# Local attention with its turns moved behind the division by four slots, and wide cross attention with a slot's matrix products in another order

## The chip, the cores and the metric

One core of a Trainium2 chip runs the whole program in one launch. The metric is the device time in microseconds. PE is TensorE, DVE is VectorE, ACT is ScalarE, POOL is GpSimd; all work from their own queues in program order and wait for each other by semaphores.

## The reference, cut to what matters

Four layers of cross attention and feed-forward work on x (8 batches of 256 tokens, 128 columns) with a context of 8 times 512 tokens. Two parts concern the change.

The feed-forward part of layer 0 holds a local attention, run twice (depth 0 and 1), with 8 heads of 64:

```python
qkv = shift_token(x) @ wqkv
q, k, v = to_heads(...)
q = l2norm(q) * qs
k = l2norm(k) * ksc
q, k = rotary_xpos(q, k)
o = local_attention(q, k, v)     # windows of 64, each sees itself and the one before
x = x + o @ wo
```

The cross attention of layer 3 has 16 heads of 64, 256 queries and 512 keys a batch: projections of queries, keys and values with biases, softmax(q k / 8 + mask) v, and a projection back to 128 columns.

## The kernel before

Both parts are software pipelines over slots. In each slot every engine runs its queue's share for several pairs of heads (or halves of a batch) at different stages. The order within a slot is written out by hand, engine by engine.

**Local attention** (`local_phase`, L1637 on; semaphores in `Bands`). A batch has four pairs of heads (`CHUNKS_L0F`), so four slots belong to a batch, 32 pairs in all, and slots run from -13. Work on the raw queries and keys goes by halves of a batch (tiles of 128 tokens, t = 0 and 1). The tuples at L1641 to L1642 say in which slot, counted from the batch's first pair, a step runs for each half: MAKE (PE projects into two banks, ACT copies them to `raw`), ROTATE (DVE: three products, L1881, L1885, L1886), MEASURE (sums of squares; POOL squares at L1668), JOIN (POOL adds, L1674), INVERT, DIVIDE (POOL, L1688), TURN (PE transposes eight blocks into the same two banks, L1742; ACT copies the keys out at L1829, DVE the queries at L1912), VALUE and OUT. MAKE and TURN share the banks `bankq` and `bankk`, so each waits (`free_qk`) until the copies of the last user are done. The copies of a turn wait, from the third batch on, until the scores of the batch two earlier are done (`a.scored`), since `qT` and `kT` have two places. The rotated data have two places as well, `m.h` and `m.o`, and the rotation waits for the turn of the batch two earlier. The scores of a pair are L1699, the largest entries L1868, the exponentials L1805, the normalization L1678 and L1680 (POOL), the transposes of the probabilities L1754, the weighing L1709.

A slot's residue is its number modulo four. TURN stands at -6 and -3: the first half's turn is in slots of residue 2, one slot after its division (-7), the second half's in residue 1, three slots after its division (-6). On POOL the division is the last step of a slot.

**Wide cross attention** (`wide_cross_phase`; semaphores in `Pairs`). A batch has eight pairs, 64 in all; slot u computes the scores of pair u, the projections of pair n = u + 2, the transposes (`turn`) of pair u - 1 and the weighing of pair u - 2. One bank, `G`, serves the key product (L2349), the query product (L2360), the four value products (L2368) and the output's projection (L2341), each behind the copy that empties it: keys ACT L2408, queries DVE L2473, values ACT L2419, output DVE L2463. Scores are L2315 (products on 64 rows, two heads side by side), the transposes L2328 into two half banks copied by ACT (L2399) and DVE (L2454), the weighing L2384 (products on 64 columns), its copy ACT L2433. DVE finds the largest entries (L2447), ACT takes the exponentials (L2392), DVE the reciprocals (L2485), POOL normalizes (L2307). Every eighth slot PE first projects a finished batch.

PE's order in a slot is: projection if due, key product, scores, query product, turn 0, values, turn 1, weighing. ACT's: copy of keys, exponentials of both heads for the first query tile, low half of turn 0, copy of values, third exponential, low half of turn 1, fourth exponential, copy of the weighed output.

Of the kernel before, what the change touches and what calls it, by code (L numbers as in the profile page):

```python
# [1636 lines left out]
def local_phase(nc, m, name, w, y, turn_cos, turn_sin, fetch=None):  # L1637
# [4 lines left out]
    INVERT, DIVIDE, TURN, VALUE, OUT = (-8,), (-7, -6), (-6, -3), (-3, -2), (8, 11)  # L1642
    with Phase(nc, name) as ph:
# [4 lines left out]
        rotating = [wide(r).rearrange("p (t a n) -> p t a n", t=QT, n=W) for r in (m.h, m.o)]  # L1648
# [10 lines left out]
        def _(pool):  # L1659
            pool.memset(m.prob[:, :, :, P:P + WIDE].rearrange("p u i n -> p (u i) n"), 0.0).then_inc(a.blanked, 1)  # L1660
            for j in a.slots:
# [21 lines left out]
                if at is not None:  # L1683
# [3 lines left out]
                    heads = rotating[b % 2][:, t].rearrange("p a (h d) -> p (a h) d", d=WIDE)  # L1687
# [3 lines left out]
        def _(pe):  # L1691
# [23 lines left out]
            for j in a.slots:  # L1715
# [19 lines left out]
                if at is not None:  # L1735
# [4 lines left out]
                    for n, bank in enumerate((bankq, bankk)):  # L1740
                        for c in range(CH):
                            last = pe.transpose(bank[:, c * P:(c + 1) * P], rotating[b % 2][:, t, n, c * P:(c + 1) * P],  # L1742
                                                m.k["ident"])
# [103 lines left out]
        def _(dve):  # L1847
            for j in a.slots:
# [23 lines left out]
                if turn is not None:  # L1872
                    b, t = turn
                    dve.wait_ge(a.taken_raw, nth(b, t))
                    if b >= 2:
                        dve.wait_ge(a.turned_qk, nth(b - 2, t))
                    qk, out, sw = by_head(m.raw[:, t]), by_head(rotating[b % 2][:, t]), by_head(swapped[:, t])
# [406 lines left out]
def wide_cross_phase(nc, m, w, fetch):  # L2284

    CH = CHUNKS_L3
    with Phase(nc, "L3x_attend") as ph:
# [23 lines left out]
        def _(pe):  # L2311
# [21 lines left out]
            for u in a.slots:  # L2333
                n = u + a.AHEAD
# [10 lines left out]
                if a.is_pair(n):  # L2345
                    b, c = a.where(n)
                    if free is not None:
                        pe.wait_ge(*free)
                    pe.matmul(G[:, :], w["wk"][:, c * P:(c + 1) * P], m.ctxT[:, b * SK:(b + 1) * SK], start=True,  # L2349
                              stop=True).then_inc(a.made_k, 1)  # L2350
                if a.is_pair(u):
                    pe.wait_ge(a.taken_k, u + 1)
                    pe.wait_ge(a.taken_q, u + 1)
                    for t in range(QT):
                        if u > 0:
                            pe.wait_ge(a.topped, 4 * (u - 1) + 2 * (t + 1))
                        scores(u, t)
                if a.is_pair(n):
                    pe.wait_ge(a.taken_k, n + 1)
                    pe.matmul(G[:, 0:S], w["wq"][:, c * P:(c + 1) * P], m.hT[:, b * S:(b + 1) * S], start=True,  # L2360
                              stop=True).then_inc(a.made_q, 1)
                if a.is_pair(u - 1):
                    turn(u - 1, 0)
                if a.is_pair(n):
                    pe.wait_ge(a.taken_q, n + 1)
                    for t in range(KT):
                        at = b * SK + t * P
                        last = pe.matmul(G[:, t * P:(t + 1) * P], m.ctxT[:, at:at + P], w["wv"][:, c * P:(c + 1) * P],  # L2368
                                         start=True, stop=True)
                    last.then_inc(a.made_v, 1)  # L2370
                    free = (a.taken_v, n + 1)
                if a.is_pair(u - 1):
                    turn(u - 1, 1)
                p = u - 2
                if a.is_pair(p):
# [10 lines left out]
                    last.then_inc(a.weighed, 1)  # L2386

        @ph.block.scalar
        def _(act):
# [11 lines left out]
            for u in a.slots:  # L2401
                n = u + a.AHEAD
# [7 lines left out]
                if a.is_pair(u):  # L2410
                    for h in range(2):
                        exponential(u, h, 0)
                if a.is_pair(u - 1):
                    take_low(u - 1, 0)
# [6 lines left out]
                if a.is_pair(u):  # L2421
                    exponential(u, 0, 1)
                if a.is_pair(u - 1):
                    take_low(u - 1, 1)
                if a.is_pair(u):
                    exponential(u, 1, 1)
                p = u - 2
                if a.is_pair(p):
                    b, c = a.where(p)
                    act.wait_ge(a.weighed, p + 1)  # L2430
                    if b >= 2:
                        act.wait_ge(a.projected, b - 1)
                    act.activation(m.oT[:, b % 2, c, :], m.pO[:, 0:S], ACT.Identity,  # L2433
                                   bias=w["bv"][:, c:c + 1]).then_inc(a.weighed_out, 1)

        @ph.block.vector
        def _(dve):
# [18 lines left out]
            for u in a.slots:  # L2456
                n = u + a.AHEAD
                b, c = a.where(u - 3)
# [6 lines left out]
                if a.is_pair(u):  # L2465
                    for h in range(2):
                        maximum(u, h, 0)
# [7 lines left out]
                if a.is_pair(u - 1):  # L2475
                    take_high(u - 1, 0)
                if a.is_pair(u):
                    for h in range(2):
                        maximum(u, h, 1)
                if a.is_pair(u - 1):  # L2480
                    take_high(u - 1, 1)
                if a.is_pair(u):
                    for h in range(2):
                        dve.wait_ge(a.exped, 4 * u + 3 + h)
# [621 lines left out]
```

## Time and profile before

| | us |
|---|---|
| three runs | 2673.09, 2673.17, 2660.75 |
| median | 2673.09 |
| profiled execution, time | 2667.24 |
| profiled execution, span | 2665.0 |

| engine | busy us in the span | share |
|---|---|---|
| PE | 2035.5 | 76% |
| DVE | 1487.6 | 56% |
| ACT | 1223.7 | 46% |
| POOL | 1110.8 | 42% |

The granted clock over the span is 0.87 of 2.4 GHz. Shares over the whole program are averages of stages with different limits, so the stages that the change touches are read one by one: with the busy times of single stretches of time first, then with the instructions in order of time. A row in order of time gives the start in us, the duration in us, the engine, the line of the kernel, the operation, what it writes and reads, how many instructions are merged, and in brackets the engine's idle time before it and what ended that.

### The profile page before, as it was taken

What the parts mean: (1) busy time and instruction counts of PE and PEld (TensorE: products, weight loads), DVE (VectorE), ACT (ScalarE), POOL (GpSimd) and SP (SyncE); (2) the same over time, 40 slices, a digit from 0 to 9 for tenths busy, and PEclk for the clock granted to TensorE, in tenths of its full rate; (3) what the DMA queues carried; (4) which work ended last, traced back from release to release, by engine and by line L of the source; (5) the groups of instructions that cost most, each with busy time, mean ns of one, the idle gap of its engine ahead of it and who ended that gap; (6) DMA issues with size and microseconds to landing.
All of it is one profiled execution on the core that took longest, in us unless ns stands there. A gap on an engine that the chain in (4) does not pass through costs nothing. (4 is left out here: it accounts for less than half of the span.)

```text
span 2665.0 us, 41995 instructions
## 1 busy us (share of the span) xinstructions
PE 2035.5 (76%) x14360; PEld 1261.7 (47%) x14361; DVE 1487.6 (56%) x3598; ACT 1223.7 (46%) x2857; POOL 1110.8 (42%) x1094
## 2 busy tenths in 40 slices
PE   2892578757875688868689749499999999559737
PEld 1441256524653233346457636256666666335425
DVE  5666676457655677543465434455555555567533
ACT  1562377426752376523234313266666666314412
POOL 2320686048821333143210044077767676335222
PEclk8896699878987699989789869699999999759958
DMA  5730000020000533011110022300000000034101
GB/s 143 85 39 6 0 1 1 1 96 1 1 1 11 114 44 47 6 44 55 57 54 1 1 73 64 108 1 1 1 1 1 1 1 1 1 37 50 15 26 61
DMA packets 80028, 83.65 MB, mean 31 GB/s; under 512 B 13984, under 2 KB 75168, under 8 KB 78912
## 3 DMA queue, kind: packets, MB, share of 16 engines
q1 hardware_dynamic: 67568, 59.76, 11.5%
q0 software_dynamic: 10528, 20.44, 2.3%
q8 instruction: 121, 1.98, 0.3%
q10 hardware_dynamic: 1728, 0.79, 0.2%
q14 instruction: 83, 0.68, 0.1%
HBM read 42.33 MB, written 19.05 MB: 23 GB/s over the span
## 5 line engine op out<-in xcount | busy, mean ns | idle before, releaser
L2307 POOL TENSOR_SCALAR L3x_prob<-L3x_prob,L3x_inverse 128x512 f32<-128x512 f32 x256 | 395.6, 1562 | 182.7 <-DVE L3x_inverse L2485 182.7
L2447 DVE CUSTOM_DVE_ANT_0 L3x_prob<-L3x_pS,L3x_mask_now 128x512 f32<-128x512 f32 x256 | 166.0, 686 | 147.3 <-PE L3x_pS L2315 147.3
L2392 ACT ACTIVATE L3x_prob<-L3x_prob,L3x_row_top 128x512 f32<-128x512 f32 x256 | 182.9, 715 | 73.0 <-DVE L3x_row_top L2447 73.0
L922 DVE TENSOR_REDUCE L1x_row_top<-L1x_pS 128x2 f32<-128x1024 f32 x128 | 155.1, 1223 | 61.0 <-PE L1x_pS L737 60.6
L866 ACT ACTIVATE L1x_prob_by_key<-L1x_pX 128x512 f32<-128x512 f32 x256 | 146.1, 597 | 89.0 <-PE L1x_pX L744 84.9
L2328 PE MATMUL L3x_pT<-const,L3x_prob 128*128 128x128 f32 x1024 | 137.3, 277 | 10.5 <-POOL L3x_prob L2307 10.5
L2315 PE MATMUL L3x_pS<-L3x_kT,L3x_qT 64*128 64x512 f32 x512 | 128.6, 621 | 0.0
L2384 PE MATMUL L3x_pO<-L3x_probT,L3x_v 128*64 128x256 f32 x1024 | 127.8, 393 | 0.7 <-ACT L3x_o_turned L2433 0.7
L2328 PEld LDWEIGHTS L3x_pT<-const,L3x_prob 128*128 128x128 f32 x1024 | 115.5, 142 | 24.7 <-POOL L3x_prob L2307 14.6
L1805 ACT ACTIVATE L0f_prob<-L0f_prob,L0f_row_top 128x128 f32<-128x128 f32 (+1 forms) x256 | 106.5, 421 | 38.4 <-DVE L0f_row_top L1868 38.0
L1731 PE MATMUL L0f_pG<-fw,hT 128*128 128x512 f32 x128 | 79.6, 754 | 41.2 <-DVE L0f_qT L1912 18.8
L744 PE MATMUL L1x_pX<-L1x_query_stack,L1x_key_stack 53*128 53x256 bf16 x512 | 99.2, 288 | 15.2 <-DMA L1x_key_stack<-key_mask 11.6
L2454 DVE COPY L3x_probT<-L3x_pT 128x512 f32<-128x512 f32 x128 | 88.5, 692 | 39.6 <-PE L3x_pT L2328 39.5
L737 PE MATMUL L1x_pS<-L1x_key_stack,L1x_query_stack 51*128 51x512 bf16 x256 | 100.1, 435 | 10.8 <-DMA L1x_key_stack<-key_mask 8.2
L922 DVE TENSOR_REDUCE L0x_row_top<-L0x_pS 128x2 f32<-128x1024 f32 x64 | 78.0, 1223 | 43.8 <-PE L0x_pS L737 43.1
L2807 ACT ACTIVATE L3f_prob_by_key<-L3f_pX 128x512 f32<-128x512 f32 x96 | 53.8, 595 | 104.8 <-PE L3f_pX L2681 102.3
L541 PE MATMUL W_pS<-const,xn 128*128 128x128 f32 x112 | 25.5, 422 | 99.0 <-DVE xn L429 99.0
L866 ACT ACTIVATE L0x_prob_by_key<-L0x_pX 128x512 f32<-128x512 f32 x128 | 73.2, 596 | 56.4 <-PE L0x_pX L744 55.8
L2384 PEld LDWEIGHTS L3x_pO<-L3x_probT,L3x_v 128*64 128x64 f32 x1024 | 69.4, 139 | 41.3 <-issue 14.3
L752 PE MATMUL L1x_pO<-L1x_prob_by_key,L1x_value_ones 128*9 128x256 f32 x1024 | 82.8, 398 | 1.1 <-ACT xn L860 1.1
L2315 PEld LDWEIGHTS L3x_pS<-L3x_kT,L3x_qT 64*128 64x128 f32 x512 | 44.5, 188 | 79.3 <-issue 79.3
L1868 DVE CUSTOM_DVE_ANT_0 L0f_prob<-L0f_pS,fw 128x128 f32<-128x128 f32 (+1 forms) x256 | 67.2, 318 | 22.7 <-PE L0f_pS L1699 22.7
(515 smaller groups left out, 5303.4 us busy)
## 6 DMA issues: line engine op xcount, KB each, us to landing
L0x_key_stack<-xw SPq DMA_DIRECT2D x48, 128.0 KB
L1x_key_stack<-xw SPq DMA_DIRECT2D x96, 64.0 KB
L3f_stacks<-L3f_qk_part SPq DMA_DIRECT2D x96, 64.0 KB
fw<-in_f_L3f SPq DMA_DIRECT2D x1, 4483.5 KB
fw<-in_f_L1f POOLq DMA_DIRECT2D x1, 4359.0 KB
fw<-in_f_L0f POOLq DMA_DIRECT2D x1, 3890.0 KB
fw<-in_f_L2f SPq DMA_DIRECT2D x1, 3460.0 KB, 10.9
L0x_query_stack<-xw SPq DMA_DIRECT2D x42, 64.0 KB
```

What stands on the lines that cost most here:

```text
L737: return pe.matmul(m.pS[:, j % 2, t * SK:(t + 1) * SK], m.qS[at:at + rows, b % 3, a.chunk(h), t * P:(t + 1) * P], m.kS[at:at + rows, b % 3 ...
L744: return pe.matmul(m.pX[:, c // 2, c % 2 * S:(c % 2 + 1) * S], m.kS[at:at + rows, b % 3, a.chunk(h), c * P:(c + 1) * P], m.qS[at:at + rows ...
L866: act.activation(m.prob[:, n % 8, 2 * half:2 * half + 2, :], m.pX[:, half, :].rearrange("p (c n) -> p c n", n=S), ACT.Exp).then_inc(a.expe ...
L922: dve.tensor_reduce(m.top[:, g % 3, at:at + 2], m.pS[:, j % 2, :].rearrange("p (t k) -> p t k", k=SK), AX_X, ALU.max, negate=True).then_in ...
L1805: act.activation(prob(j)[:, i, part], prob(j)[:, i, part], ACT.Exp, scale=-1.0, bias=m.top[:, j % 3, i, t:t + 1], accum_out=m.total[:, j % ...
L2307: pool.tensor_scalar(prob(u, h, t), prob(u, h, t), m.inverse[:, u % 2, h, t:t + 1], None, ALU.mult).then_inc(a.normed, 1)
L2315: last = pe.matmul(m.pS[:, 2 * t + h, :], m.qT[at:at + WIDE, u % 3, t * P:(t + 1) * P], m.kT[at:at + WIDE, u % 3, :], start=True, stop=True)
L2328: last = pe.transpose(m.pT[:, half, (c * QT + t) * P:(c * QT + t + 1) * P], prob(u, h, t)[:, at:at + P], m.k["ident"])
L2384: last = pe.matmul(m.pO[at:at + WIDE, 0:S], m.v[:, p % 5, t, at:at + WIDE], probT(p, h)[:, t, :], start=t == 0, stop=t == KT - 1)
L2392: act.activation(prob(u, h, t), prob(u, h, t), ACT.Exp, scale=-1.0, bias=m.top[:, u % 2, h, t:t + 1], accum_out=m.total[:, u % 2, h, t:t + ...
L2447: dve.tensor_tensor_reduce(prob(u, h, t), m.pS[:, 2 * t + h, :], m.mask_now[:, b % 2, :], -1.0, 3.0e38, ALU.add, ALU.min, accum_out=m.top[ ...
L2454: dve.tensor_copy(probT(u, h)[:, 2:4, :], turned_half(1)).then_inc(a.high_copied, 1)
```

## The change

In the local attention TURN becomes (-3, -2): both halves are turned four slots after their division. The rotated data get a third place, `m.sel`, and all places are counted modulo three. The rotation waits for the turn of the batch three earlier.

```diff
-    INVERT, DIVIDE, TURN, VALUE, OUT = (-8,), (-7, -6), (-6, -3), (-3, -2), (8, 11)
+    INVERT, DIVIDE, TURN, VALUE, OUT = (-8,), (-7, -6), (-3, -2), (-3, -2), (8, 11)
-        rotating = [wide(r)... for r in (m.h, m.o)]
+        rotating = [wide(r)... for r in (m.h, m.o, m.sel)]
-                    here = rotating[b % 2][:, t]
+                    here = rotating[b % 3][:, t]
-                    if b >= 2:
-                        dve.wait_ge(a.turned_qk, nth(b - 2, t))
+                    if b >= 3:
+                        dve.wait_ge(a.turned_qk, nth(b - 3, t))
```

In the wide cross attention the same instructions stand in another order within a slot.

```diff
 PE, in a slot u (n = u + 2, p = u - 2)
+  scores(u, 0), scores(u, 1)
   projection of a finished batch, if due
+  weighing of p
   key product of n
-  scores(u, 0), scores(u, 1)
-  query product of n
   turn(u - 1, 0)
-  value products of n
+  query product of n
   turn(u - 1, 1)
-  weighing of p
+  value products of n
 ACT
+  exponential(u, 0, 0), exponential(u, 1, 0), exponential(u, 0, 1)
+  copy of the weighed output of p
+  exponential(u, 1, 1)
   copy of the keys of n
-  exponential(u, 0, 0), exponential(u, 1, 0)
-  take_low(u - 1, 0)
+  take_low(u - 1, 0), take_low(u - 1, 1)
   copy of the values of n
-  exponential(u, 0, 1)
-  take_low(u - 1, 1)
-  exponential(u, 1, 1)
-  copy of the weighed output of p
 DVE
+  the four largest-entry passes of u
   addition of a projected batch, if due
-  maximum(u, 0, 0), maximum(u, 1, 0)
-  copy of the queries of n
-  take_high(u - 1, 0)
-  maximum(u, 0, 1), maximum(u, 1, 1)
-  take_high(u - 1, 1)
   the two reciprocals of u
+  take_high(u - 1, 0)
+  copy of the queries of n
+  take_high(u - 1, 1)
```

The waits in front of each of these steps stay as they were. POOL's order is the same.

## Rows read from the trace of the kernel before

**Rows 1.** Busy time by stretch, first local phase: length, then each engine, clock, DMA.
```profile
261.35:477.40 216.05, 163.59 (x1126) 108.34 (x1128) 144.91 (x428) 128.32 (x407) 150.97 (x109) 0.87 0.01 3
261.80:314.99 53.19, 29.51 (x56) 11.80 (x57) 33.77 (x31) 13.65 (x27) 29.09 (x12) 0.65 0.03 8
314.99:432.06 117.07, 91.99 (x657) 63.62 (x656) 86.80 (x264) 78.55 (x248) 99.85 (x69) 0.91 0.00 1
390.69:394.78 4.09, 4.09 (x38) 2.94 (x36) 4.05 (x16) 3.76 (x14) 3.48 (x3) 1.00 0.02 4
394.78:403.41 8.63, 5.80 (x39) 4.52 (x37) 4.98 (x14) 2.54 (x11) 8.63 (x6) 0.80 0.00 0
```

**Rows 2.** Order of time, local attention, slots of residue 2 and 3.
```profile
395.94 2.34 POOL L1688 TENSOR_TENSOR o<-o,L0f_inv_norm 128x1024 f32<-128x1024 f32 x1
396.45 0.68 DVE L1912 COPY L0f_qT<-L0f_pG 128x512 f32<-128x512 f32 x1
...
398.43 1.92 PE L1742 MATMUL L0f_pG<-const,o 128*128 128x128 f32 x8 [2.83 <-POOL o L1688]
...
404.35 0.69 DVE L1912 COPY L0f_qT<-L0f_pG 128x512 f32<-128x512 f32 x1 [4.59 <-PE L0f_pS L1699]
...
405.09 1.12 PE L1731 MATMUL L0f_pG<-fw,hT 128*128 128x512 f32 x2 [0.86 <-DVE L0f_qT L1912]
```

**Rows 3.** Order of time, local attention, before the first scores.
```profile
306.27 2.82 DVE L1886 TENSOR_TENSOR key_mask<-L0f_raw,xw 128x512 f32<-128x512 f32 x1
...
309.75 1.97 PE L1742 MATMUL L0f_pG<-const,o 128*128 128x128 f32 x8 [6.75 <-DVE L0f_qT L1912]
```

**Rows 4.** Order of time, wide cross attention, one regular slot.
```profile
2006.10 1.99 PE L2315 MATMUL L3x_pS<-L3x_kT,L3x_qT 64*128 64x512 f32 x8
2006.20 0.69 ACT L2408 ACTIVATE L3x_kT<-L3x_pG,xw 128x512 f32<-128x512 f32 x1 [0.57 <-PE L3x_pG L2349]
...
2008.01 0.72 ACT L2392 ACTIVATE L3x_prob<-L3x_prob,L3x_row_top 128x512 f32<-128x512 f32 x1 [1.11 <-DVE L3x_row_top L2447]
...
2008.02 0.70 PE L2360 MATMUL L3x_pG<-hT,xw 128*128 128x256 f32 x2
...
2008.55 1.04 PE L2328 MATMUL L3x_pT<-const,L3x_prob 128*128 128x128 f32 x8
...
2008.75 0.48 DVE L2473 TENSOR_SCALAR L3x_qT<-L3x_pG,xw 128x256 f32<-128x256 f32 x1 [0.17 <-PE L3x_pG L2360]
...
2009.42 1.06 PE L2368 MATMUL L3x_pG<-xw,ctxT 128*128 128x128 f32 x8
...
2010.37 1.09 PE L2328 MATMUL L3x_pT<-const,L3x_prob 128*128 128x128 f32 x8
...
2011.39 1.95 PE L2384 MATMUL L3x_pO<-L3x_probT,L3x_v 128*64 128x256 f32 x16
...
2011.72 0.58 ACT L2399 ACTIVATE L3x_probT<-L3x_pT 128x512 f32<-128x512 f32 x1
...
2012.20 0.71 ACT L2392 ACTIVATE L3x_prob<-L3x_prob,L3x_row_top 128x512 f32<-128x512 f32 x1
2012.35 6.18 POOL L2307 TENSOR_SCALAR L3x_prob<-L3x_prob,L3x_inverse 128x512 f32<-128x512 f32 x4 [2.04 <-DVE L3x_inverse L2485]
...
2013.26 1.12 PE L2349 MATMUL L3x_pG<-ctxT,xw 128*128 128x512 f32 x2
2013.38 0.47 ACT L2433 ACTIVATE L3x_o_turned<-L3x_pO,xw 128x256 f32<-128x256 f32 x1 [0.38 <-PE L3x_pO L2384]
```

**Rows 5.** Busy time by stretch, wide cross attention: three slots, and the tail.
```profile
2006.10:2014.32 8.22, 8.22 (x53) 5.07 (x53) 4.59 (x13) 5.65 (x13) 6.18 (x5) 1.00 0.01 3
1886.02:1894.14 8.12, 8.12 (x53) 5.05 (x52) 4.54 (x13) 5.65 (x13) 1.91 (x2) 1.00 0.00 0
1872.75:1886.02 13.27, 12.09 (x85) 8.72 (x84) 5.01 (x14) 5.64 (x13) 10.38 (x7) 1.00 0.01 2
2264.60:2306.88 42.28, 33.26 (x211) 21.46 (x210) 14.60 (x40) 16.96 (x39) 22.75 (x15) 0.88 0.00 1
```

More of the change, by code:

```diff
@@ L1741, in _ @@
                         for c in range(CH):
-                            last = pe.transpose(bank[:, c * P:(c + 1) * P], rotating[b % 2][:, t, n, c * P:(c + 1) * P],
+                            last = pe.transpose(bank[:, c * P:(c + 1) * P], rotating[b % 3][:, t, n, c * P:(c + 1) * P],
                                                 m.k["ident"])
@@ L2333, in _ @@
             for u in a.slots:
-                n = u + a.AHEAD
+                n, p = u + a.AHEAD, u - 2
+                if a.is_pair(u):
+                    pe.wait_ge(a.taken_k, u + 1)
+                    pe.wait_ge(a.taken_q, u + 1)
+                    for t in range(QT):
+                        if u > 0:
+                            pe.wait_ge(a.topped, 4 * (u - 1) + 2 * (t + 1))
+                        scores(u, t)
                 b, c = a.where(u - 3)
@@ L2344, in _ @@
                     free = (a.added, b + 1)
[L2345 to L2374, printed above, removed]
                 if a.is_pair(p):
@@ L2386, in _ @@
                     last.then_inc(a.weighed, 1)
+                if a.is_pair(n):
+                    b, c = a.where(n)
+                    if free is not None:
+                        pe.wait_ge(*free)
+                    pe.matmul(G[:, :], w["wk"][:, c * P:(c + 1) * P], m.ctxT[:, b * SK:(b + 1) * SK], start=True,
+                              stop=True).then_inc(a.made_k, 1)
+                if a.is_pair(u - 1):
+                    turn(u - 1, 0)
+                if a.is_pair(n):
+                    pe.wait_ge(a.taken_k, n + 1)
+                    pe.matmul(G[:, 0:S], w["wq"][:, c * P:(c + 1) * P], m.hT[:, b * S:(b + 1) * S], start=True,
+                              stop=True).then_inc(a.made_q, 1)
+                if a.is_pair(u - 1):
+                    turn(u - 1, 1)
+                if a.is_pair(n):
+                    pe.wait_ge(a.taken_q, n + 1)
+                    for t in range(KT):
+                        at = b * SK + t * P
+                        last = pe.matmul(G[:, t * P:(t + 1) * P], m.ctxT[:, at:at + P], w["wv"][:, c * P:(c + 1) * P],
+                                         start=True, stop=True)
+                    last.then_inc(a.made_v, 1)
+                    free = (a.taken_v, n + 1)
         @ph.block.scalar
@@ L2401, in _ @@
             for u in a.slots:
-                n = u + a.AHEAD
+                n, p = u + a.AHEAD, u - 2
+                if a.is_pair(u):
+                    for h in range(2):
+                        exponential(u, h, 0)
+                    exponential(u, 0, 1)
+                if a.is_pair(p):
+                    b, c = a.where(p)
+                    act.wait_ge(a.weighed, p + 1)
+                    if b >= 2:
+                        act.wait_ge(a.projected, b - 1)
+                    act.activation(m.oT[:, b % 2, c, :], m.pO[:, 0:S], ACT.Identity,
+                                   bias=w["bv"][:, c:c + 1]).then_inc(a.weighed_out, 1)
+                if a.is_pair(u):
+                    exponential(u, 1, 1)
                 if a.is_pair(n):
@@ L2457, in _ @@
                 n = u + a.AHEAD
+                if a.is_pair(u):
+                    for t in range(QT):
+                        for h in range(2):
+                            maximum(u, h, t)
                 b, c = a.where(u - 3)
```

34 lines of the change are left out of this document (8 added, 26 removed).

## The prediction

> **What bounds the kernel now.** I read the busy time of the stretches first, because the change touches three of them: two local attention phases of 216.05 us each and the wide cross attention. In a local phase [rows 1] there are three parts: 53.19 us before the first scores, 117.07 us for the scores of five batches while later batches are still being made, and a light rest. In the 117.07 us PE is busy for 91.99, DVE 86.80, ACT 78.55 and POOL 99.85: nobody is full, so chains of waits set the time, with POOL nearest to a bound (17.2 us idle). The slots show where: the one of 4.09 us and the one of 8.63 us hold the same kinds and numbers of products. The long one is a slot 2 (counting slots within a batch of four), POOL is busy through all of it, and the granted clock falls to 0.80.
>
> The order of time [rows 2] says why; this stands once in every batch. In slot 2 PE turns the first half of a batch that POOL divides at the end of slot 1. DVE is done with the previous turned bank at 397.13 (396.45 + 0.68), POOL with the division at 398.28, and PE starts at 398.43 after 2.83 us idle, at half the clock. Then DVE's copy out of that bank waits 4.59 us for the scores of slot 3, since it overwrites queries that these still read, and PE's next projection waits 0.86 us for the copy. Before the first scores the same copy stands behind a rotation on DVE, and PE idles 6.75 us [rows 3].
>
> The wide phase is another case. A regular slot lasts 8.22 us and PE is busy in all of it; POOL's four normalizations fill 6.18 us and end just as the second turn begins (2012.35 + 6.18 = 2018.53 = 2010.31 + 8.22, against a turn at 2010.37) [rows 4, 5]. In the slot after a projection, where POOL is early, the length is 8.12. So PE's own stream is 8.12 and POOL adds 0.1. A slot with a projection lasts 13.27.
>
> **Local attention, part by part.** Nothing is added or dropped: 16 turns a phase, their copies, rotations and divisions stay. The first half's turn moves three slots later, the second half's one; each falls into a slot that held a turn before (slots 1 and 2), apart from the ends. A third buffer lets the rotation write while two batches wait to be turned.
> - POOL's division then lies four slots ahead of its turn: PE's wait on it goes. What is late next is the copy of the turn of slot 1, which DVE reaches after its rotation, at 397.13. PE can start about 397.2 rather than 398.43, 1.2 us sooner, and with the clock still high it needs 4.09 us for the slot plus 1.6 of wait: 5.7 instead of 8.63, 2.9 saved.
> - The copy no longer meets scores that it would overwrite (those are done two slots earlier): the 4.59 of DVE and ACT and the 0.86 of PE go. Together 3.8 us a batch on PE's path.
> - That is more than POOL has to give. Its work is 99.85 in the five batches and would be the bound; with 1 us a batch that it can't fill (it waits for rotations and raw values at the start) they take 99.85 + 5 = 105, so 12 saved. The bounds: 17 (POOL never idle) and 2 (below).
> - Before the first scores: the copy behind the rotation stops holding up two projections. Redone with the same durations, DVE finishes its third pair of rotations some 5.5 us sooner, and the scores start by as much. Bounds 2 and 8. Each queue keeps its other instructions in order; a turn later at the other end costs 0.9, in light slots.
>
> Sum of a phase 5.5 + 12 - 0.9, about 17; two phases 34.
>
> The port is the doubt. A rotation's product of 0.68 us took 2.82 against POOL's addition [rows 3], and most rotations in the five batches already run stretched. The Trainium skill (SBUF — State Buffer, "Who interferes with whom") says that a DVE instruction with two SBUF inputs and a GpSimd one that reads SBUF lock each other out for a whole instruction. The row agrees: this speaks against a change that keeps POOL busier, and is the first rival below.
>
> **Wide cross attention, part by part.** No instruction changes. On PE the scores come first, then the projection if there is one, then the weighing of two slots back, and after it key product, turn 0, query product, turn 1, values. PE's costs, start to start [rows 4]: scores 1.92, weighing 1.87, key product 1.06 (0.96 if no change of array shape follows: the query product with half the columns takes 0.53, plus 0.43), query product 0.53 (0.43 in a full-array run), a turn or the values 0.87, and 0.10 more where the shape changes after it. The order before changes shape four times a slot, the new one three times (to rows, to columns, to full). New: 1.92 + 1.87 + 0.96 + 0.87 + 0.43 + 0.87 + 0.97 = 7.89 us. The step from row tiles to column tiles has no row; the nearest are changes that cost 0.1 to 0.2. I take 0.2, with bounds of 0 and 0.7, what all four changes of today's slot cost together. The skill's page TensorEngine Tiling (Key Properties) says that every change of tiling mode drains the engine; by that the new change isn't free, and 7.89 holds no gain for it.
>
> The gain is not reached, since a wait is added. The query product follows ACT's copy of the keys, which now stands behind four exponentials and the copy of the weighed output; behind PE's wait stand turn 1, the values and the next scores. ACT's first exponential starts 1.91 after the scores; four of 0.72 follow; the output's copy lasts 0.47 and occupies ACT for some 0.35 (a copy of 0.58 lets the next start after 0.48); the keys' copy ends 0.69 later: 1.91 + 2.88 + 0.35 + 0.69 = 5.83. From the end of a copy to the first product that waited are 0.19 (2008.75 + 0.48 to 2009.42). So the query product starts at 6.02, not 5.62, and the slot is 6.02 + 0.43 + 0.87 + 0.97 = 8.29. With the output's copy at 0.26 to 0.47 it is 8.2 to 8.4. POOL starts 4.7 after the scores rather than 6.25 and ends at 2.6 of the next slot, against a turn at 4.8: out of the way.
>
> The projection stood between the weighing and the next keys and waited for a copy on each side: 13.27 - 8.22 = 5.05, of which 32 products like those of a turn (0.109) are 3.5 and the rest 1.55 is waiting. Now the output's copy is a slot old and the weighing covers DVE's addition: 3.5 remain. DVE's reciprocals stand behind that addition, which POOL's slack hides. A batch: 13.27 + 8.12 + 6 x 8.22 = 70.7 before, 8 x 8.29 + 3.4 = 69.7 after: 1 us, seven times. The tail from the 61st pair, 42.28 [rows 5], has POOL in the path of two slots. After: 8.3 + 6.8 (no products for new pairs), then 4.7 + 6.2 of POOL, 2 for turn and copies, 2 weighing, 0.6 copy, 3.9 projection, 0.5 addition = 35. That is 7 us. The start gains 2: the third key product (1.06, double at half clock) no longer stands ahead of the first scores. Sum 7 + 7 + 2 = 16.
>
> **How the numbers follow.** The profiled execution has a span of 2665.0 and a time of 2667.2 us; 2667.2 - 34 - 16 = 2617, and I forecast 2616. The median of the runs before, 2673.1, lies 6 us above that execution and the lowest run 6.5 below it; the forecast is that of an execution like the profiled one. A difference of 0.5%, 13 us, is about what a measurement can tell from no change.
> - **Forecast**, chance 0.54: 2600 to 2634.
> - **DVE and POOL block each other**, 0.18. If the rotations slide under POOL's long operations, three products take 6 to 7 us instead of about 4.2, twice a batch: 4 to 5 us more on DVE's 17.4, whose chain with the copy behind it then takes 22 or more against today's 23.4. The five batches save 2 to 5 us instead of 12: 2616 + 2 x 8 = 2632 to 2640. For it: [rows 3]; against: POOL's order within a batch doesn't change.
> - **ACT isn't late in the wide phase**, 0.15: 7.89 a slot, 58 x 0.40 = 23 less, 2593. For it speaks only that 0.3 to 0.4 us of chain are worked out, not seen.
> - **The two cancel or don't act**, 0.08: the first rival, and a regrouping that buys nothing because the step from row to column tiles takes 0.3 to 0.6 more than I put, which delays the weighing, the output's copy, and so the keys' copy. 58 x 0.45 = 26 given back: 2640 + 26 = 2666, no change.
> - **Slower**, 0.05: that same step, at its place between scores and weighing. It is on PE's path and, through the output's copy on ACT, on the other one too. Slower begins where it eats 50 us in 64 slots, 0.8 us a slot more; at 1.1 us the time is 2616 + 70 = 2686. Against it: all four changes of today's slot together don't cost that much.
>
> Range: from the third case's 2593 with a little room to the first rival's end with 12 us for a larger step: 2588 to 2652; it leaves out the last two cases and a few hundredths. Faster by over 0.5%: 0.54 + 0.18 + 0.15 = 0.87; within: 0.08; slower: 0.05.
>
> **What would show it.** Right: in the local phases no wait of the turn on POOL's division and none of the turned copies on the scores; PE's wait in slot 2 on DVE's copy; about 21 us a batch with POOL busy for over 19 of it; first scores 5 us sooner. In the wide phase slots of 8.2 to 8.4, PE waiting for the keys' copy, 11.8 for a slot with a projection, no PE wait on POOL. Wrong: rotations' products of 2 us and more in most slots, a batch of over 23; a gap of over 0.4 between scores and weighing; granted clock below 1.00 in regular wide slots.

## The result, and the profile after

The changed kernel takes 2635.3 us (median of 4 runs, 2632.56 to 2636.86) beside 2673.13 us of the kernel before (4 runs on the same chip, 2660.75 to 2675.59). The ratio is 0.9867, interval 0.9848 to 0.9887: faster by 38 us, where 51 were forecast (2667.2 to 2616). The forecast was made for an execution like the profiled one; from profiled execution to profiled execution (2667.24 to 2634.28) the gain is 33 us. The median lies in the forecast range, 1.3 us above the end of the likeliest case and inside the first rival's 2632 to 2640. The span of the profiled execution fell from 2665.0 to 2632.4, by 32.6.

I cut both traces at the same events: a local phase from GpSimd's fill of L1660 to the last residual addition of L1919, the wide phase from its first key product to its last addition. (A local phase before lasts 224.2 us so measured; the 216.05 of [rows 1] and of the prediction's first sentence stopped ahead of its last outputs. No term of the sum rests on it.) "Rest" is what follows the five batches.

| stretch, us | before | after | saved | forecast |
|---|---|---|---|---|
| local phase 1, to the first scores | 53.64 | 49.54 | 4.1 | 5.5 |
| local phase 1, five batches | 117.07 | 108.78 | 8.3 | 12 |
| local phase 1, rest | 53.51 | 55.80 | -2.3 | -0.9 |
| local phase 2, the same three | 53.46, 117.03, 53.50 | 49.48, 111.86, 53.04 | 4.0, 5.2, 0.5 | 5.5, 12, -0.9 |
| wide phase | 595.91 | 579.49 | 16.4 | 16 |
| all else in the span | | | -3.5 | 0 |

The wide phase came out as worked out; the local phases gave 10.1 and 9.6 us instead of 17 each. The busy time by stretch, of the changed kernel, answers to [rows 1 and 5]: in order the lead, the five batches and one slot of phase 1, the five batches of phase 2, and the wide phase. The columns are those of [rows 1].

```profile
263.53:313.07 49.54, 26.35 (x49) 10.72 (x49) 34.05 (x30) 13.04 (x26) 29.75 (x13) 0.72 0.03 9
313.07:421.85 108.78, 88.49 (x657) 60.33 (x656) 93.70 (x264) 78.98 (x248) 97.94 (x66) 0.94 0.00 1
387.86:398.41 10.55, 6.13 (x38) 4.54 (x36) 9.05 (x17) 3.94 (x14) 9.24 (x6) 0.68 0.00 0
589.78:701.64 111.86, 90.49 (x657) 61.46 (x656) 94.86 (x263) 78.64 (x248) 100.49 (x68) 0.92 0.01 1
1695.94:2275.43 579.49, 565.00 (x3584) 357.07 (x3584) 307.52 (x841) 357.02 (x833) 400.12 (x264) 0.99 0.02 9
```

In the five batches VectorE (third engine column) is busy for 93.70 us where it was 86.80 [rows 1], with the same 264 instructions: some of them became longer. Nobody is full: 10.8 of 108.78 are idle on POOL, where the prediction allowed 5. And one slot of 10.55 us stands at a clock of 0.68, longer than the 8.63 of [rows 1].

The waits of that stretch, of the kernel before (columns: engine, line, whom it waited for, us in total, times, longest):

```profile
DVE L0f_qT L1912 <- PE L0f_pS L1699: 23.4, 5, 5.8
ACT L0f_prob L1805 <- DVE L0f_row_top L1868: 14.1, 7, 2.7
PE L0f_pG L1742 <- POOL h L1688: 10.3, 3, 4.4
PE L0f_pG L1742 <- POOL o L1688: 5.8, 2, 3.0
PE L0f_pG L1731 <- DVE L0f_qT L1912: 3.5, 4, 0.9
```

And of the changed kernel:

```profile
ACT L0f_prob L1805 <- DVE L0f_row_top L1868: 24.7, 15, 4.9
PE L0f_pG L1742 <- DVE L0f_qT L1912: 12.5, 5, 4.4
```

The waits that were to go are gone: the turn on the division (16.1 us in five times), the copy on the scores (23.4), the projection on the copy (3.5). In their place PE's turn waits 12.5 us for DVE's copy of the queries, and ACT's exponentials wait 10.6 us more for the row tops (the largest entries): both times for DVE. What DVE does then stands in the order of time of the slot of 10.55 us:

```profile
386.16 1.22 DVE L1881 TENSOR_TENSOR h<-L0f_raw,xw 128x1024 f32<-128x1024 f32 x1
386.26 2.88 POOL L1688 TENSOR_TENSOR sel<-sel,L0f_inv_norm 128x1024 f32<-128x1024 f32 x1
387.31 2.38 DVE L1885 TENSOR_TENSOR key_mask<-L0f_raw,xw 128x512 f32<-128x512 f32 x1
389.11 2.78 POOL L1674 TENSOR_TENSOR h<-h,key_mask 128x1024 f32<-128x1024 f32 x1
389.61 2.82 DVE L1886 TENSOR_TENSOR key_mask<-L0f_raw,xw 128x512 f32<-128x512 f32 x1
392.36 0.68 DVE L1912 COPY L0f_qT<-L0f_pG 128x512 f32<-128x512 f32 x1
393.09 1.97 PE L1742 MATMUL L0f_pG<-const,o 128*128 128x128 f32 x8 [4.42 <-DVE L0f_qT L1912]
393.80 0.40 ACT L1805 ACTIVATE L0f_prob<-L0f_prob,L0f_row_top 128x128 f32<-128x128 f32 x1 [4.93 <-DVE L0f_row_top L1868]
```

A rotation (L1881, L1885, L1886) of 1.22 + 0.68 + 0.68 = 2.6 us when undisturbed takes 6.4 here. The two engines go by turns: GpSimd's division ends at 389.14 and the product behind it 0.55 later; its addition ends at 391.89, the next product 0.54 later. GpSimd loses too, 2.88 for a division of 1.90. That is the first rival as the prediction wrote it ("three products take 6 to 7 us"), but it is one rotation of the ten in the five batches, and the rival had put two in every batch; two more met GpSimd's squares and lost 2.38 us on one product. All ten together take 42.2 us of DVE, 38.1 before. The Trainium skill (SBUF — State Buffer, "Who interferes with whom") says that the port pair that VectorE and GpSimd share is an exclusive lock, and that the order in which two instructions were issued decides who blocks. The trace agrees: each product ends about its own length behind GpSimd's end.

Before the first scores the wait on that copy did not go either. It stands at another turn, the second of the first batch, and is longer: 8.57 us for the 6.75 of [rows 3]. The copy it waits for stands behind a rotation that met GpSimd's long operations and took 6.2 us (300.22 to 306.43).

```profile
307.21 1.97 PE L1742 MATMUL L0f_pG<-const,h 128*128 128x128 f32 x8 [8.57 <-DVE L0f_qT L1912]
```

The wide phase, order of time of one regular slot, beside [rows 4]:

```profile
2223.74 1.99 PE L2315 MATMUL L3x_pS<-L3x_kT,L3x_qT 64*128 64x512 f32 x8
2225.65 0.72 ACT L2391 ACTIVATE L3x_prob<-L3x_prob,L3x_row_top 128x512 f32<-128x512 f32 x1 [1.21 <-DVE L3x_row_top L2443]
2225.66 1.95 PE L2361 MATMUL L3x_pO<-L3x_probT,L3x_v 128*64 128x256 f32 x16
...
2227.53 1.13 PE L2368 MATMUL L3x_pG<-ctxT,xw 128*128 128x512 f32 x2
2227.78 0.45 ACT L2411 ACTIVATE L3x_o_turned<-L3x_pO,xw 128x256 f32<-128x256 f32 x1
2228.14 0.71 ACT L2391 ACTIVATE L3x_prob<-L3x_prob,L3x_row_top 128x512 f32<-128x512 f32 x1
2228.50 1.04 PE L2328 MATMUL L3x_pT<-const,L3x_prob 128*128 128x128 f32 x8
2228.84 0.67 ACT L2420 ACTIVATE L3x_kT<-L3x_pG,xw 128x512 f32<-128x512 f32 x1
2229.57 0.70 PE L2374 MATMUL L3x_pG<-hT,xw 128*128 128x256 f32 x2
2230.14 1.07 PE L2328 MATMUL L3x_pT<-const,L3x_prob 128*128 128x128 f32 x8
2231.04 1.06 PE L2382 MATMUL L3x_pG<-xw,ctxT 128*128 128x128 f32 x8
2232.03 1.99 PE L2315 MATMUL L3x_pS<-L3x_kT,L3x_qT 64*128 64x512 f32 x8
```

ACT runs from 2225.65 without a gap: three exponentials, the output's copy (0.36 to the next start), the fourth exponential, the keys' copy up to 2229.51. The query product starts 5.83 us after the scores, where 6.02 was worked out; from it to the next scores it takes 2.46 (0.57 + 0.90 + 0.99), where 2.27 was. The slot is 8.29, as worked out, but by luck: two errors of 0.19 cancel. Most of the first comes from a row read wrongly. The product follows the end of the copy by 0.06 us (2229.51 to 2229.57), not by 0.19; the 0.19 was taken from values at 2009.42, which stand 0.87 behind turn 0 (2008.55) in [rows 4] and so at PE's own pace, not behind a wait. And between scores and weighing PE takes 1.92, as it did from the scores to whatever followed before [rows 4].

### The profile page after: what moved, and what is told of

It reads as the page before. It is cut to its first block and busy times, and to the rows that moved or that the text cites. A ratio compares the mean times of both kernels' runs of the same rounds, so it can differ in the third digit from the quotient of the medians.

```text
span 2632.4 us, 41990 instructions
## 1 busy us (share of the span) xinstructions
PE 2032.3 (77%) x14361; PEld 1262.8 (48%) x14361; DVE 1511.9 (57%) x3598; ACT 1217.9 (46%) x2857; POOL 1113.7 (42%) x1094
## 3 DMA queue, kind: packets, MB, share of 16 engines
q1 hardware_dynamic: 67568, 59.76, 11.6%
## 5 line engine op out<-in xcount | busy, mean ns | idle before, releaser
L922 DVE TENSOR_REDUCE L0x_row_top<-L0x_pS 128x2 f32<-128x1024 f32 x64 | 78.0, 1222 | 44.2 <-PE L0x_pS L737 43.5
L2398 ACT ACTIVATE L3x_probT<-L3x_pT 128x512 f32<-128x512 f32 x128 | 75.5, 590 | 52.0 <-PE L3x_pT L2328 51.9
```

The source lines that it names most:

```text
L922: dve.tensor_reduce(m.top[:, g % 3, at:at + 2], m.pS[:, j % 2, :].rearrange("p (t k) -> p t k", k=SK), AX_X, ALU.max, negate=True).then_in ...
```

## The experiments

They look at three questions: do the two parts add up, what holds the local phases, and is the wide slot set by ACT's chain. The five batches of the local phases are given as phase 1 and phase 2.

**The local part alone.** The kernel before the first five hunks of the diff.

> The changed local attention alone, with the wide cross attention as before. If the two parts don't meet (they are separate phases with a barrier between), this saves what the two local phases show in the trace of the whole change, 224.2 to 214.1 and 224.0 to 214.4 us: 2673 - 20 = 2653 us. If the local part owed some of its gain to the other part or to other places of the program, it comes out over 5 us from that.

2646.8 us (2639.7 to 2651.84) against 2671.93, ratio 0.9916, interval 0.9887 to 0.9945. The local phases last 214.20 and 209.35 us, 10.0 and 14.6 less, and the wide one 596.50, as before. The sum of 24.7 is less than 34: the miss is in the local part and needs no wide part. The time lies 6.2 us below the 2653 expected, more than the 5 that were named as a limit. In the phases the difference is one thing: phase 2 is 5 us shorter than in the whole changed kernel, with the same code. The last run comes back to it.

**The wide part alone.** The kernel before with the remaining hunks.

> The regrouped wide cross attention alone, the local attention as before. In the trace of the whole change this phase went from 595.9 to 579.5 us: 2673 - 16 = 2657 us, slots of 8.29. The two gains of this run and of the local part alone then add up to that of the whole change (38 by the medians, 36 by the phases).

2653.58 (2645.43 to 2664.02), ratio 0.9935, interval 0.9916 to 0.9954. The wide phase lasts 584.44, its slots 8.29 and those with a projection 11.95; the local ones 224.19 and 223.99, as before. The wide part alone so gives 11.5 us of the 16.4. Its regular slots are the same; the first scores (14.04 us after the start, for 13.09), the first two slots (10.04 and 9.18 us) and the end (21.47 for 19.83 from the last scores) are longer, the first two slots at a granted clock of 0.72 for 0.93 and the last stretch at 0.95 for 1.00. In their phases the two parts give 24.7 + 11.5 = 36.2, together 36.1. That this fits so well is luck: alone the local part gave 5.0 more than in the whole and the wide part 4.9 less. By the medians they give 25.1 + 18.4 = 43.5 against 37.8, which the intervals allow. So the parts add up within some 5 us, and no closer than that is shown.

**The third buffer alone.**
```diff
-        rotating = [... for r in (m.h, m.o)]
+        rotating = [... for r in (m.h, m.o, m.sel)]
     ... TURN = (-6, -3), as before; b % 3 and b - 3 in the rotation
```

> Only the third place for rotated data; the turns stay in their slots (-6 and -3), the wide part as before. Theory: the place for itself buys next to nothing, since in the batches only 0.2 us of DVE's wait for a turn is seen; before the first scores one rotation waited 1.3 us for a turn. Local phases 222 to 224 us instead of 224. Rival: the rotation's freedom from the turn is the gain, and the place moved is not: 214 to 216 us.

2668.71 in one run; local phases 224.03 and 223.98. The buffer buys nothing without the later turn, as expected.

**ACT's keys' copy earlier in the wide phase.** The changed kernel with:
```diff
-                if a.is_pair(u):
-                    exponential(u, 1, 1)
                 ... copy of the keys
+                    take_low(u - 1, 0)
+                if a.is_pair(u):
+                    exponential(u, 1, 1)
                 if a.is_pair(u - 1):
-                    for h in range(2):
-                        take_low(u - 1, h)
+                    take_low(u - 1, 1)
```
and DVE's second reciprocal behind the queries' copy.

> The changed kernel, with ACT's copy of the keys and the low half of turn 0 ahead of the fourth exponential, and DVE's second reciprocal behind the copy of the queries. Theory, that a regular wide slot of 8.29 is set by the query product's wait for the keys' copy: the copy then starts when the key product is done, 4.96 after the scores instead of 5.10, the query product starts at 5.84 and the queries' copy becomes late next; slots of 8.15 to 8.2, the phase 6 to 8 us shorter, 2628 us. Rival, that PE's own stream with its changes of array shape sets the 8.29: nothing changes, 2635 us.

2626.82 (2620.14 to 2631.45), ratio to the kernel before 0.9841, interval 0.9813 to 0.9869. The wide phase falls from 579.49 to 570.47, by 9.0 where 6 to 8 were expected, and a regular slot to 8.17. The order of time, PE and the keys' copy:

```profile
2223.86 1.99 PE L2315 MATMUL L3x_pS<-L3x_kT,L3x_qT 64*128 64x512 f32 x8
2225.78 1.95 PE L2361 MATMUL L3x_pO<-L3x_probT,L3x_v 128*64 128x256 f32 x16
2227.66 1.13 PE L2368 MATMUL L3x_pG<-ctxT,xw 128*128 128x512 f32 x2
2228.62 1.04 PE L2328 MATMUL L3x_pT<-const,L3x_prob 128*128 128x128 f32 x8
2228.82 0.69 ACT L2418 ACTIVATE L3x_kT<-L3x_pG,xw 128x512 f32<-128x512 f32 x1 [0.46 <-PE L3x_pG L2368]
2229.56 0.70 PE L2374 MATMUL L3x_pG<-hT,xw 128*128 128x256 f32 x2
2230.14 1.06 PE L2328 MATMUL L3x_pT<-const,L3x_prob 128*128 128x128 f32 x8
```

The query product now starts 5.70 us after the scores. So the wait that the prediction added (query product behind ACT's chain) was real. It is not quite gone: the copy now starts as the key product ends (2228.79) and ends at 2229.51, and the query product follows 0.05 later. But the slot is not the 7.89 of PE's stream either: start to start I read 1.92, 1.88, 0.96, 0.94, 0.58, 0.90, 0.99, where I had put 1.92, 1.87, 0.96, 0.87, 0.43, 0.87, 0.97. The turn and the query product stand 0.07 and 0.15 higher than in the sum. The 0.07 fits that rest of the wait, as the product starts right behind the copy; the 0.15 is there in the changed kernel too (0.57), and its cause is open.

**GpSimd's join and division as fills, before and changed.** In both kernels, with `fill` a memset and its wait:
```diff
-                    pool.tensor_tensor(here, here, swapped[:, t], ALU.add)...
+                    fill(here); fill(here[:, :, 0:P]); pool.memset(here, 0.1)...
-                    pool.tensor_tensor(heads, heads, each(...), ALU.mult)...
+                    fill(heads); pool.memset(heads, 0.1)...
```

> The kernel before, with GpSimd's join of the rotation's halves replaced by three fills of constants and its division by two fills: the addition and the division are left out, the order and all waits stay, and GpSimd reads nothing there. Theory P (GpSimd's reading operations stretch the rotations): the rotation's products of 2.4 to 2.9 us go to 1.3 and less, and the mean of a rotation's product falls by a third or more. The turn in slot 2 still waits for GpSimd, so the five batches lose little, 117 to 110 to 116 a phase. Rival W (the moved turn's place in the queues costs the gain, whoever reads): the same here. Together with the next run it tells the two apart.

> The changed kernel with the same two operations replaced by fills. Theory P: rotations of 1.3 us and less, no slot of 10 us, no wait of 4 us of the turn on the copy of the queries, and the five batches take at least 12 us less than in the kernel before with the same fills, in both phases (about 100 against 112). Rival W: the turn waits for DVE's copies behind the row tops and the rotation as before, slots of 9 us and more stay, and the difference stays at 5 to 8 us a phase as in the two kernels with their real operations.

In the kernel before so changed, the five batches take 110.89 and 110.88 us; the busy time by stretch:

```profile
308.61:419.50 110.89, 87.84 (x658) 59.88 (x657) 86.86 (x264) 78.64 (x248) 96.02 (x100) 0.95 0.00 1
```

In the changed kernel so changed they take 101.89 and 101.30. The differences are 9.0 and 9.6, between the 5 to 8 of rival W and the 12 of theory P. And P was wrong on a point: in the kernel before, the rotations did not change (DVE 86.86 against 86.80). The traces show why: in the five batches of that kernel they never met the join, and the division only at its start. What stands beside them there are the squares and the normalizations of the probabilities, which still read here. So this pair didn't tell the theories apart, and the next one was made.

**Every operation of GpSimd in the local phases as fills.** As above, and
```diff
-                    pool.tensor_tensor(m.squares[:, t, :], raw, raw, ALU.mult)...
+                    fill(m.squares[:, t, :]); pool.memset(m.squares[:, t, :], 0.1)...
     ... and likewise the two normalizations of prob(u)
```

> The kernel before, with every product and sum of GpSimd in the local phases replaced by fills of constants of about the same length (squares, join, both normalizations of the probabilities, division; all of these are left out of the computation), so that GpSimd writes but reads nothing beside a rotation. Theory P (a rotation that meets a reading operation of GpSimd is stretched, and the moved turn makes it meet the long ones): a rotation here is 1.22 + 0.68 + 0.68 us every time. The turn still waits for the division: five batches about 108 to 112.

> The changed kernel with the same fills. Theory P: all five batches alike at 18 to 20 us, no slot of 10 us, in both phases the same, and the five take at least 12 us less than the kernel before with the same fills (96 to 99). Rival W (the places of the turn and the copies in the queues hold the gain down): batches of 22 to 23 stay although every rotation is short, and the difference is 9 us or less, as with the fewer fills.

The kernel before so changed, five batches of phase 1:

```profile
305.96:407.77 101.81, 84.53 (x657) 57.85 (x657) 75.42 (x264) 78.66 (x248) 86.48 (x147) 0.98 0.00 1
```

The changed kernel so changed:

```profile
300.47:391.65 91.18, 83.89 (x657) 56.06 (x656) 76.67 (x264) 78.74 (x248) 85.51 (x145) 1.00 0.01 1
```

and the order of time on its DVE and GpSimd:

```profile
318.74 1.22 DVE L1891 TENSOR_TENSOR o<-L0f_raw,xw 128x1024 f32<-128x1024 f32 x1
319.88 0.68 DVE L1895 TENSOR_TENSOR key_mask<-L0f_raw,xw 128x512 f32<-128x512 f32 x1
320.48 0.69 DVE L1896 TENSOR_TENSOR key_mask<-L0f_raw,xw 128x512 f32<-128x512 f32 x1
321.08 0.82 DVE L1913 TENSOR_SCALAR L0f_norm<-L0f_inv_norm 128x32 f32<-128x32 f32 x1
```
```profile
319.34 1.15 POOL L1664 MEMSET L0f_prob<- 128x256 f32 x3
...
320.91 0.95 POOL L1664 MEMSET L0f_squares<- 128x1024 f32 x1
```

Each of the 30 products of the ten rotations in either kernel takes 1.22 or 0.68 us (to 0.01), beside fills: a two-input product isn't hindered by an operation that only writes. DVE needs 75 to 77 us instead of 87 to 95. The changed kernel's slowest batch is 19.94, both phases agree (91.18 and 91.03) and no slot of 10 us is left, as P said; the clock is 1.00.

The lengths missed. The kernel before took 101.81, where P expected 108 to 112, and the changed one 91.18, where it expected 96 to 99. The difference between them is 10.6 and 10.7, where P asked for at least 12 and W for 9 or less. It lies between them, so neither stands as it was written. Nor does it give contention a price: with the real operations the later turn is worth 5.2 and 8.3 us here and 11.6 in three phases of other executions (below), so the 10.7 without contention lies inside the range with it. (Fills also change when everything else starts, and they are shorter: POOL is busy for 86.5 us instead of 99.9 in the kernel before.)

What the pair does tell is POOL's idle time. In the changed kernel it is 5.7 us (91.18 less 85.51), the 5 that the prediction allowed; with the real operations it is 7.1 to 11.4. The kernel before has 15.3 with these fills and 17.2 without. Over the whole phase the later turn saves 12.6 with fills (198.86 to 186.30), against 17 in the prediction: 4.7 in the lead, 10.6 in the batches and a loss of 2.7 at the end. So some of what is missing from 17 has nothing to do with contention.

**The queries' copy ahead of the rotation.** The changed kernel, DVE's TURN block moved from behind INVERT to ahead of ROTATE.

> The changed kernel with DVE's copy of the turned queries ahead of the rotation in a slot of the local phase. Theory: the waits of the turn and the scores' turn on that copy (9.3, 4.4 and 4 us in a phase) go, and one to three us of them reach the five batches: 109 and 112 to 106 and 108, 2629 in all. Rival: ACT's exponentials wait for the row tops, which still stand behind the rotation, so nothing moves beyond 1 us a phase, 2634 to 2636; or PE becomes late for the copy, which now waits at the head of DVE's queue for PE's turn and holds the rotation up: 2640.

2633.0 (2629.41 to 2637.12), ratio 0.9862, interval 0.9837 to 0.9886: not to be told from the changed kernel's 0.9867. The turn's wait on that copy is gone from the waits; in its place stand PE's turn of the probabilities waiting 9.4 us for the copy of L1858, and ACT still waits 23.0 us for row tops. The five batches take 107.27 and 107.23. The local phases last 210.4 and 210.3, and the same again in the next run. The unedited code has eight local phases on record, from 209.3 to 214.4, 212.6 on average; some 2 us a phase may be the edit's, but that is within this spread and not shown. Of the two rivals the first is nearer: the row tops stand behind the rotation as before.

**Both corrections.**

> The changed kernel with both corrections: in the wide phase ACT's copy of the keys and its first low half ahead of the fourth exponential, which took 9 us off the wide phase, and in the local phases the copy of the queries ahead of the rotation. If they add up: 2635 - 9 - 6 = 2620. If the local edit buys nothing: 2626 as with the first alone.

2623.59 (5 runs, 2613.69 to 2624.76), ratio to the kernel before 0.9826, interval 0.9806 to 0.9845; the wide phase 570.46. The time lies between the 2620 and the 2626 expected, so it doesn't say whether the local edit buys anything. It beats both kernels, by 1.7% and some 0.4%; nearly all of the second gain is the wide edit's, whose own interval (0.9813 to 0.9869) overlaps.

**The squares behind the normalizations.** The version with both corrections, and GpSimd's block of squares moved down:
```diff
             for j in a.slots:
-                ... squares of the batch being rotated
                 ... join; two normalizations
+                ... squares of the batch being rotated
                 ... division
```

> The version with both corrections, and in the local phases GpSimd's squares behind its two normalizations of the slot instead of ahead of them, so that the rotation's first products meet the short operations and not the 2.3 us one. Theory P: the products of 2.38 us against the squares go, the five batches fall from 107 to 101 to 104 a phase, in all 2614 to 2618. Rival: the squares now end later, the rotation's last product meets them instead, and the five batches stay within 2 us of 107: 2622 to 2626.

2646.05 (6 runs, 2643.11 to 2648.86), ratio 0.9914, interval 0.9899 to 0.9929: 22 us slower than the version it was made from, outside what either theory gave. The five batches take 122.54 and 122.29. This run shows most clearly what such meetings can cost. DVE, one batch (columns as in the orders of time above):

```profile
366.54 1.97 DVE L1889 TENSOR_TENSOR sel<-L0f_raw,xw 128x1024 f32<-128x1024 f32 x1
368.43 2.39 DVE L1893 TENSOR_TENSOR key_mask<-L0f_raw,xw 128x512 f32<-128x512 f32 x1
370.74 2.82 DVE L1894 TENSOR_TENSOR key_mask<-L0f_raw,xw 128x512 f32<-128x512 f32 x1
```
GpSimd beside it:
```profile
365.54 1.89 POOL L1681 TENSOR_TENSOR L0f_squares<-L0f_raw 128x1024 f32<-128x1024 f32 x1
367.39 2.88 POOL L1688 TENSOR_TENSOR o<-o,L0f_inv_norm 128x1024 f32<-128x1024 f32 x1
370.23 2.78 POOL L1667 TENSOR_TENSOR sel<-sel,key_mask 128x1024 f32<-128x1024 f32 x1
```

The edit set three long operations in a row, squares, division and (of the next slot) addition, beside every second rotation: 7.2 us for it in this batch, and 2.39 and 2.82 for its last two products in all five. The first rotation of each batch kept its last two products at 0.68. The sum of the rotations rose by 10.5 us in the five batches (45.35 to 55.81) and their length by 15.3 (from 107.23). The expectation looked at the first rotation and forgot the division behind the squares.

**The changed kernel once more**, with no edit.

> The changed kernel once more, unedited. In its profile the second local phase took 214.4 us with five batches of 111.9, while the same code in two other kernels (the local part alone, and the one with the keys' copy early) took 209.3 with 105.5. If the meeting of rotations with GpSimd's long operations is set anew in each execution, the second phase is anywhere from 209 to 215 here, with the sum of its rotations longer by as much as its batches are; if it hangs on the code of the wide phase alone, it is 214.4 again. The first phase is 214 either way, the wide one 579.5.

2631.69 in one run, span 2629.9. The wide phase is 579.50 and phase 2 lasts 214.42 with five batches of 111.90, both as before, which favoured the second reading; but phase 1, "214 either way", lasts 210.75 with 105.44, which neither gave. Busy time by stretch, the third and the fourth of its five batches:

```profile
352.33:374.46 22.13, 18.70 (x150) 12.77 (x149) 19.47 (x54) 17.26 (x52) 22.13 (x15) 1.00 0.00 1
374.46:399.27 24.81, 20.16 (x151) 14.22 (x149) 20.59 (x55) 16.38 (x52) 24.24 (x18) 0.93 0.00 1
```
and the same two in the first profile of the changed kernel:
```profile
353.14:376.69 23.55, 20.12 (x150) 14.19 (x148) 19.52 (x54) 17.39 (x52) 23.55 (x17) 0.93 0.00 1
376.69:403.43 26.74, 20.47 (x150) 14.46 (x148) 22.34 (x55) 16.38 (x52) 22.39 (x16) 0.87 0.00 1
```

The third batch has the same rotations in both (9.11 and 9.12 us in all) and differs by 1.4 us of PE's busy time at a lower granted clock, 0.93 against 1.00. The rotations of the next batch then stand otherwise against GpSimd: 9.91 us here, 10.45 there. What lowered the clock in the one execution and not in the other no run shows. In all, the eight local phases of this code on record (this run, the whole change, the local part alone, the earlier keys' copy) have five batches of 105.4 to 105.5 (three times), 108.8 to 108.9 (three times) and 111.9 (twice).

## Why the prediction was right in sign and range, and wrong in size

- **What bounds the local phases**: chains of waits, with POOL nearest to full. This held, and holds after: 7 to 11 us idle on POOL in the five batches.
- **The waits that go**: in the five batches all three went, as the lists of waits show.
- **"What is late next is the copy of the turn of slot 1, which DVE reaches after its rotation"**: right in name. The size was wrong: "1.6 of wait" was worked out from a rotation of the length seen before; the wait became 12.5 us in five times, up to 4.4. One wait took most of the other's place, 16.1 for 12.5.
- **The five batches, "12 saved" of the first local phase and the second**: this is the step that failed. Its argument was that the work of POOL would be the bound, 99.85 + 5 = 105. POOL's work was as put (97.9 and 100.5), but its idle time was 10.8 and 11.4 and the saving 8.3 and 5.2. What the 5 left out is DVE: the moved turn lets batches start at other moments, rotations meet the squares, the division and the addition (2.4 and 2.8 us a product), and what waits for DVE then comes late. With GpSimd reading nothing the idle time is 5.7, which speaks for this, though POOL's work is shorter there too. How much a meeting costs depends on where it falls: in three of eight phases of the same code 105.4 to 105.5 are reached, 11.6 saved, and these have stretched rotations too (41.6 us of them, 42.2 and 43.6 in the others). So the forecast length exists, but it is one of three, and what selects between them is open.
- **Before the first scores, 5.5**: 4.1 and 4.0; inside the bounds of 2 and 8. PE's wait on a copy behind a rotation didn't go, it stands at another turn (8.57 us), behind a rotation of 6.2. In the changed kernel with all fills it is 1.2, and the lead saves 4.7 against the same fills in the kernel before.
- **The later turn at the end, 0.9**: the turn itself costs that, in the seventh batch (13.82 to 14.69 in every profile). The rest of the difference lies in the sixth: 16.98 before, 18.42 in phase 1 and 15.64 in phase 2. With all fills it is 18.8, so contention is not the reason; the cause is open.
- **First rival** ("the five batches save 2 to 5 us instead of 12"): its mechanism was at work: three of the ten rotations of the five batches in phase 1 and five in phase 2 take 4.6 us and more of DVE, where none had over 4.3 before, and one in each takes 6.4. Its time fits best, but by luck: its 2 to 5 were passed by 5.2 and 8.3, and the lead and the start of the span gave less than the sum had. "Against: POOL's order within a batch doesn't change" was a weak reason, since what counts is when DVE arrives.
- **The wide phase, 16**: 16.4. By its own terms: to the first scores 15.86 to 13.09 (2.8 for 2); from the first scores to the 62nd 537.8 to 531.3 (6.5 for 7), with slots of 8.29 as worked out and 11.95 for those with a projection, where 11.8 was forecast (the two errors of 0.19 within the regular slot aside). A full batch saves 0.8, not 1 (70.78 to 69.98), seven times 5.6; the first slots give the rest. The tail from there 42.28 to 35.1 (7.2 for 7). The step from row to column tiles costs no more than the others, so neither the fourth nor the fifth case was near. The 7.89 slot fell with ACT's chain. With most of that wait taken off by the earlier keys' copy the slot came to 8.17, of which 0.15 has no cause on record.
- **Nothing else changes**: 3.5 us were lost outside the three phases, 2.2 of them ahead of the first local phase. It starts at 263.53 instead of 261.35, and at 260.3 to 265.4 in the other kernels of this study, so these 2.2 are scatter.

## What to carry to other kernels

When a wait is taken off a chain, redo the next chain with the durations at the moments that it will then have: here the new wait stood behind two-input products on VectorE, and their length depends on what GpSimd is doing then. Before moving an operation of either engine, list which long operations it will stand beside, in every slot of the pattern, not just in the one being mended; one such move cost 15 us in five batches. And one profile doesn't settle a difference of a few us in such a stage: the same code gave three lengths. In the wide phase every engine's queue was redone by hand, start to start from rows, with the new wait looked for at each product, and the sum held: 16.4 for 16, though with small errors in it that cancel.

## What was not expected of the hardware

- A VectorE instruction of 0.17 us (L1903, 128x32, one input) took 1.87 beside GpSimd's squares, which run from 381.89 to 384.18 in the changed kernel:

```profile
382.35 1.87 DVE L1903 TENSOR_SCALAR L0f_norm<-L0f_inv_norm 128x32 f32<-128x32 f32 x1
```

  It took 0.82 beside a fill that only writes (above, ending at 321.90 with the fill at 321.86), while two-input products ran beside the same kind of fill at 0.68. The Trainium skill (SBUF — State Buffer, "Who interferes with whom") tells these two apart: an instruction such as a tensor_scalar may take both shared ports and so block against any GpSimd operation, a product with two inputs only against one that reads. The rows agree with both halves.
- The same code gives several lengths, a few us apart, in one program and across executions: five batches of 105.4, 108.8 or 111.9 us, while the kernel before gave 117.0 to 117.1 every time. A chain that fits the rows, argued and not shown by an edit: a slot that waits for DVE leaves PE idle (4.42 us in the slot of 10.55), the granted clock is lower there (0.68), the turn behind it takes 1.97 us where 1.09 is usual, and the next rotation stands beside another operation of GpSimd. It needs the order of this kernel: with all fills both phases agreed to 0.2 us (91.18 and 91.03), and with the queries' copy ahead of the rotation the five batches took 107.2 to 107.3 in all four phases on record, collisions and all.
